# A three-stage layer on Trainium2: new order of the first stage, cross-attention's end, the scan and its tail, and C spread once for both halves of the channels

## The chip, the cores and the metric

The kernel runs on the 8 cores of one Trainium2 chip. The batch of 32 sequences is cut into 8 parts of 4, and the cores don't talk to each other. The metric is the device time of the slowest core, in microseconds. Each core has TensorE (PE, matrix products into PSUM), VectorE (DVE), ScalarE (ACT), GpSimd (POOL, which doesn't read PSUM in this kernel) and SyncE (SP, here only DMA issues). Each of them works through its own list in order; semaphores tie the lists together.

## The reference, cut to what matters

```
x = x + cross_attention(layernorm(x), ctx)   # 16 heads of 128, 4 kv heads, rope, rms norm of q and k
x = x + scan_layer(layernorm(x))             # 256 channels, 16 states
h = layernorm(x); x = h + self_attention(rmsnorm(h)) ; x = x + experts(rmsnorm(x))  # 16 experts, top 6

# the scan layer
dt_low, B, C = split(x @ x_proj.T)           # 128, 16 and 16 columns
dt = softplus(dt_low @ dt_proj.T + b)
for every token l:   h = exp(dt*A) * h + dt*B[l]*x[l]      # h: 256 channels x 16 states
                     y[l] = sum over n of h[:, n] * C[l, n]
out = y + D * x
```
(The last block also adds the normalised h as its residual. All data is float32.)

## The kernel before, in words

A core holds 256 tokens as two tiles of 128 (tile 0, tile 1); each tile is two sequences of 64. The 256 columns are two halves of 128. Weights come as 53 pieces of at most 1024 columns into a ring of 12 slots (class Weights). Each piece is rounded to a high part by ScalarE (round, L112) and the rest is taken by `rest` (L117), on VectorE or on GpSimd; a product of such weights is three passes: high by high, high by low, low by high.

The program is four blocks written out by hand, each with one list for each engine; at the end of a block all engines meet.

**Cross-attention (L303).** Eight steps, one for each kv group and tile, in the order XA_ORDER. A step projects the queries, the context's keys and values and the token's keys and values (for step s + 2), takes the softmax of step s (exps, inverse, normalise), turns the probabilities (p_turn), copies them to SBUF (PT[0] by ScalarE at L495, PT[1] by VectorE), multiplies them with the values, splits the result in a high and a low part (OT) and adds the output product to ACC. T is a ring of two PSUM banks for everything that is turned, J one of two banks for the projections. Ahead of the steps stands a first stage: X and its layer norm, the first weight pieces, the context's split, and the projections of steps 0 and 1. GpSimd does `norms` (rope's sum and the root-mean-square scale) and the low part of every other piece. Lists XA_ROUNDS, XA_DVE_RESTS and XA_POOL_RESTS (L294) say which piece is rounded, and its rest taken, in which step; SA_SPLITS does the same for self-attention. In steps 5 to 7 the scan's inputs for tile 0 (object `first`, class ScanInputs, L160) are woven in.

`keep_warm` issues products of the identity whose result nobody reads.

**Scan (L940).** Sixteen batches q: tile, half of the channels and four states; q and q + 1 are the two halves of the same four states. For each batch ScalarE makes the decays (L1007, four instructions) and, for each second batch, the diagonals of B (L993, four instructions for four states); TensorE makes the input BX by one product of 512 columns (L1090) and spreads C over the partitions (L1099, four products, each batch by itself); VectorE runs the recurrence (L1050) and multiplies the states with C (L1037, cy); GpSimd adds two halves of the states (L1073, cs; the last two batches are done by VectorE, L1042); TensorE adds the rest into Y by the identity (L1106). state, cy and cs are rings of 3, the decays a ring of 5, BX one of 3 banks, CB one of 2. Tile 1's inputs (`second`) are made inside batches 0 to 6. At the end VectorE adds Y to X.

**Self-attention (L1140)** begins with the layer norm's statistics, the two normalised tensors xn and X2, the turning of xn, its high and low parts HT, and only then the first projection. **The experts** follow.

The diff touches cross_attention, selective_scan, the head of self_attention, ScanInputs and Weights.

## Time and profile before

| | |
|---|---|
| runs | 291.82, 292.58, 292.98 us, median 292.58 |
| profiled execution | 291.45 us |
| its span on the slowest core (5) | 289.2 us (285.8 to 289.2 over the cores) |
| TensorE busy | 253.7 us (88%) |
| ScalarE busy | 187.7 us (65%) |
| VectorE busy | 182.5 us (63%) |
| GpSimd busy | 139.4 us (48%) |
| DMA | 27.65 MB, mean 96 GB/s |

An execution's time is a little longer than the span from its first to its last instruction. The page comes from one profiled execution and from its slowest core. A busy TensorE is not TensorE at its peak: products are pipelined and the ends of two that follow each other overlap in the rows. The granted clock is given as a share of 2.4 GHz. The seams on core 5: first stage to 29.5 us, steps 0 to 5 of cross-attention to 91.8, steps 6 and 7 to 111.4, scan to 152.8, self-attention's norm to 157.7, self-attention to 225.8, experts to the end.

### The profile page before, as it was taken

Reading aid. Unit: us, or ns where it says so; the run is one execution under the profiler, and the core shown is the slowest. Engines: PE = TensorE matmul, PEld = TensorE weight load, DVE = VectorE, ACT = ScalarE, POOL = GpSimd, SP = SyncE. Lnnn points to the kernel's source line nnn. Section 1 sums busy time; section 2 is a strip of 40 time slices with the busy share of each in tenths; the row PEclk is TensorE's granted clock in tenths of the full one; section 3 lists DMA queues with packets and bytes.
Section 4 is the critical chain, followed back from the end, with each engine's and each line's share of the span. In section 5 each row is a group of like instructions: output and inputs, shape, how many; then the busy total and the mean of one; then the engine's idle time right before and its main releaser. Section 6 shows DMA issues by size and latency. Waiting matters only on the chain. (4 is left out here: it accounts for less than half of the span.)

```text
span 289.2 us, 5444 instructions; the slowest of 8 cores (285.8 to 289.2 us)
## 1 busy us (share of the span) xinstructions
PE 253.7 (88%) x1801; PEld 224.2 (78%) x1801; DVE 182.5 (63%) x512; ACT 187.7 (65%) x603; POOL 139.4 (48%) x136
## 2 busy tenths in 40 slices
PE   5587798999998796888976999999998799999995
PEld 4475598898887574554555899999998699999994
DVE  2659576786697555578995454445544447878762
ACT  2466998988988366598932465566555378676621
POOL 1275487976877140124430177777566016333332
PEclk9859999999999799899999999999999999999999
DMA  6998265210262022000000201333334406563001
GB/s 146 305 353 290 77 112 161 74 73 4 73 219 75 0 74 75 0 0 0 3 0 1 75 0 37 117 124 109 111 109 123 152 9 204 174 200 128 0 3 36
DMA packets 9531, 27.65 MB, mean 96 GB/s; under 512 B 1040, under 2 KB 2320, under 8 KB 9408
## 3 DMA queue, kind: packets, MB, share of 16 engines
q1 hardware_dynamic: 9024, 26.16, 28.3%
q0 software_dynamic: 336, 1.08, 2.2%
q8 instruction: 15, 0.25, 0.3%
q14 instruction: 12, 0.10, 0.1%
q10 hardware_dynamic: 144, 0.07, 0.1%
HBM read 27.82 MB, written 0.26 MB: 97 GB/s over the span
## 5 line engine op out<-in xcount | busy, mean ns | idle before, releaser
L117 POOL TENSOR_TENSOR w_low<-w_raw,w_high 128x1024 fp32r<-128x1024 f32 (+1 forms) x24 | 58.7, 2445 | 13.1 <-ACT w_high L112 12.7
L112 ACT ACTIVATE w_high<-w_raw 128x1024 fp32r<-128x1024 f32 (+1 forms) x53 | 49.5, 946 | 4.3 <-DMA w_raw<-w_attn_dram 4.3
L1575 POOL TENSOR_TENSOR me_HH<-me_hw,me_HH 128x256 fp32r<-128x256 f32 x25 | 19.1, 762 | 38.6 <-ACT me_HH L1483 38.6
L117 DVE TENSOR_TENSOR w_low<-w_raw,w_high 128x768 fp32r<-128x768 f32 (+1 forms) x29 | 33.4, 1152 | 5.6 <-ACT w_high L112 5.6
L128 PE MATMUL sa_J<-sa_HT,w_high 128*128 128x256 f32 x128 | 24.7, 291 | 0.9 <-DVE sa_HT L1290 0.9
L1322 POOL TENSOR_TENSOR sa_PR<-sa_PR,sa_rinv 128x256 f32<-128x256 f32 x16 | 9.8, 613 | 31.9 <-DVE sa_rinv L1267 31.9
L1073 POOL TENSOR_TENSOR ss_cs<-ss_cy 128x256 f32<-128x256 f32 x14 | 10.2, 725 | 30.4 <-DVE ss_cy L1037 30.4
L1050 DVE TENSOR_TENSOR_SCAN ss_state<-ss_decay,ss_BX 128x512 f32<-128x512 f32 x16 | 19.4, 1214 | 7.0 <-ACT ss_decay L1007 5.5
L128 PE MATMUL me_ACC<-w_high,me_HH 128*128 128x256 f32 x100 | 22.2, 284 | 0.1
L128 PE MATMUL xa_J<-w_high,xa_XT 128*128 128x256 f32 (+1 forms) x60 | 19.9, 384 | 1.8 <-DVE xa_XT L560 1.1
L128 PEld LDWEIGHTS sa_J<-sa_HT,w_high 128*128 128x128 f32 x128 | 19.5, 189 | 1.1 <-DVE sa_HT L1290 1.1
L1477 ACT ACTIVATE me_sg<-me_G 128x256 f32<-128x256 f32 x25 | 9.5, 382 | 15.4 <-PE me_G L128 15.3
L1218 ACT ACTIVATE sa_PR<-sa_MS,sa_nmax 128x128 f32<-128x128 f32 x32 | 12.6, 396 | 10.4 <-DVE sa_nmax L1262 10.4
L1007 ACT ACTIVATE ss_decay<-si_dt,A 128x126 f32<-128x126 f32 x64 | 19.4, 386 | 0.0
L128 PE MATMUL me_G<-me_HT,w_high 128*128 128x256 f32 x100 | 18.8, 281 | 0.4 <-ACT me_sg L1477 0.4
L1090 PE MATMUL ss_BX<-ss_on_diagonal,ss_UT 128*128 128x512 f32 x32 | 17.5, 640 | 1.5 <-ACT ss_UT L274 1.5
L128 PE MATMUL me_U<-me_HT,w_high 128*128 128x256 f32 x100 | 18.6, 279 | 0.0
L128 PE MATMUL sa_J<-sa_HT,w_low 128*128 128x256 f32 x64 | 17.9, 280 | 0.0
L128 PEld LDWEIGHTS me_ACC<-w_high,me_HH 128*128 128x128 f32 x100 | 17.1, 189 | 0.8 <-POOL me_HH L1575 0.5
L416 ACT ACTIVATE xa_sq<-xa_J 128x128 f32<-128x128 f32 x56 | 14.7, 282 | 3.5 <-DVE xa_t L571 1.7
L1262 DVE CUSTOM_DVE_ANT_0 sa_MS<-sa_S,smask 128x128 f32<-128x128 f32 x32 | 8.0, 288 | 14.0 <-PE sa_S L1353 14.0
L1243 ACT ACTIVATE sa_OT<-sa_PO 128x256 fp32r<-128x256 f32 x16 | 6.1, 383 | 16.3 <-PE sa_PO L1397 16.2
(247 smaller groups left out, 805.9 us busy)
## 6 DMA issues: line engine op xcount, KB each, us to landing
w_raw<-w_attn_dram SPq DMA_DIRECT2D x28, 512.0 KB, 5.3
w_raw<-w_moe_dram SPq DMA_DIRECT2D x25, 384.0 KB, 3.2
sel_bc<-sel_bc_dram POOLq DMA_DIRECT2D x1, 768.0 KB, 9.1
xa_ctx_raw<-ctxT_dram SPq DMA_DIRECT2D x2, 256.0 KB, 9.4
plain<-plain_dram SPq DMA_DIRECT2D x1, 324.0 KB, 16.8
X<-x_dram SPq DMA_DIRECT2D x2, 128.0 KB, 6.6
xa_tab<-rope_norm_dram SPq DMA_DIRECT2D x1, 256.0 KB, 8.2
out_dram<-X SPq DMA_DIRECT2D x1, 256.0 KB, 2.2
```

What stands on the lines that cost most here:

```text
L112: act.activation(self.part(HI, j), self.raw(j), ACT.Copy).then_inc(self.rounded, 1)
L117: engine.tensor_tensor(self.part(LO, j), self.raw(j), self.part(HI, j), ALU.subtract).then_inc(self.ready(j)[0], 1)
L128: last = pe.matmul(out, lhs(a), rhs(b), start=start and (a, b) == THREE[0], stop=stop and (a, b) == THREE[-1], **kw)
L416: return act.activation(sq[:, head, :], src, ACT.Square, scale=HD ** -0.5, accum_out=ss[s % 2][:, head, :])
L1007: last = act.activation(decay[q % DECAY_RING][:, m, :, 1:], inputs[t].dt[:, half, :].rearrange("p (b l) -> p b l", l=LEN)[:, :, 1:], ACT.E ...
L1050: dve.tensor_tensor_scan(state[q % RING][:].rearrange("p m t -> p (m t)"), decay[q % DECAY_RING][:].rearrange("p m b l -> p (m b l)"), BX[ ...
L1073: pool.tensor_tensor(cs[q % RING][:], cy[q % RING][:, 0:2, :], cy[q % RING][:, 2:4, :], ALU.add).then_inc(cs_full, 1)
L1090: pe.matmul(BX[q % BB_RING][:, :], UT[t][:, half, :], on_diagonal[t][:, states[0]:states[0] + WIDE, :], start=True, stop=True).then_inc(bx ...
L1218: last = act.activation(PR[h % 2][:, t, :], MS[h % 2][:, t, :], ACT.Exp, bias=nmax[h % 2][:, t:t + 1], scale=-1.0, accum_out=rsum[h % 2][: ...
L1322: pool.tensor_tensor(PR[h % 2][:], PR[h % 2][:], rinv[h % 2][:, :, None].broadcast_to([P, NT, P]), ALU.mult).then_inc(pr_full, 1)
L1477: act.activation(sg[i % 2][:], G[i % 2][:, 0:TOKENS], ACT.Silu).then_inc(sg_full, 1)
L1575: pool.tensor_tensor(HH[i % 2][:, LO], hw[i % 2][:], HH[i % 2][:, HI], ALU.subtract).then_inc(hh_full, 1)
```

## The change

First stage: the kv piece 1 is loaded ahead of the rope tables, the mask from SP's queue after the second context load; the rests of pieces 1 and 3 are cut in two halves of columns, one for GpSimd and one for VectorE; the rope weights are made by GpSimd, and the scale -HD ** -0.5 goes into q_copy; step 0's scores and softmax come ahead of the projections of step 1; the warming products are 3, 6 and 4, and 2 before the first scores. Steps: the second rounding of a step comes after the copy of the probabilities; OT has two buffers. The last two steps have lists of their own (last_two). The class ScanAhead holds the scan's first buffers, so that input 0 and decays 0 are made in cross-attention. In the scan GpSimd makes the diagonals and the products with C of batches 2, 6, 10 and 12 from a copy in SBUF that ScalarE makes; C is spread once for q and q + 1; X is added into Y by TensorE; the last batch isn't summed in halves but product by product, in two parts. The norm of tile 0 is made by ScalarE beside the last batches, that of tile 1 right after, and the turned and split inputs are ready when self-attention begins. Pieces 18 and 20 are rounded and split in self-attention's heads 0 and 1 in addition.

```diff
+    def rest_half(self, engine, j, source):
+        at = slice(source * PIECE // 2, (source + 1) * PIECE // 2)
+        engine.wait_ge(self.rounded, j + 1)
+        engine.tensor_tensor(self.part(LO, j)[:, at], self.raw(j)[:, at], self.part(HI, j)[:, at],
+                             ALU.subtract).then_inc((self.ready_pool, self.ready_dve)[source], 1)
...
-XA_ROUNDS = [([5, 6], [7]), ([8, 9], []), ([10, 11], []), ([12, 13], []), ([14, 15], []), ([16, 17], []), ([18], []), ([], [])]
-XA_DVE_RESTS = [[4], [6], [8], [10], [12], [14], [16], []]
-XA_POOL_RESTS = [[5], [7], [9], [11], [13], [15], [17], [18]]
-SA_SPLITS = {h: 19 + h for h in range(HEADS - 1)}
+XA_ROUNDS = [([5], [6], [7]), ([8], [9], []), ([10], [11], []), ([12], [13], []), ([14], [15], []), ([16], [17], [])]
+XA_DVE_RESTS = [[4], [6], [8], [10], [12], [14]]
+XA_POOL_RESTS = [5, 7, 9, 11, 13, 15, 16, 17]
+CY_ON_POOL = (2, 6, 10, 12)
+SA_SPLITS = {0: [18], 1: [19, 20], **{h: [19 + h] for h in range(2, HEADS - 1)}}
...
 # cross-attention, SP
+            w.load(sp, 1)
             sp.dma_start(tab[:], d["rope_norm"]).then_inc(tab_in, 16)
-            w.load(sp, 1)
...
 # cross-attention, TensorE
+            def last_two():
+                q_turn(END)
+                k_turn(END)
+                p_turn(END - 1, 0)
+                scores(END)
+                p_turn(END - 1, 1)
+                values(END - 1, 0)
+                values(END - 1, 1)
+                refill(pe, j_use["scan0"], J_act, J_dve)
+                first.turn(pe, scan_banks[0])
+                p_turn(END, 0)
+                p_turn(END, 1)
+                refill(pe, j_use["scan1"], J_act, J_dve)
+                first.project(pe, scan_banks[1])
+                values(END, 0)
+                values(END, 1)
+                first.expand(pe, scan_banks[0])
+                pe.wait_ge(x_full, 1)
+                output(END - 1)
+                output(END)
+                first.turn_u(pe, scan_banks[1])
+                pe.wait_ge(first.xf_full, 2)
+                ahead.make_input(pe, 0)
...
             keep_warm(pe, S[0].rearrange("p a n -> p (a n)"), ident, 3)
             x_turn(0)
-            keep_warm(pe, S[0].rearrange("p a n -> p (a n)"), ident, 5)
+            keep_warm(pe, S[0].rearrange("p a n -> p (a n)"), ident, 6)
             first_query()
+            keep_warm(pe, S[0].rearrange("p a n -> p (a n)"), ident, 4)
             first_context()
             project_kv(0)
             project_q(1)
             q_turn(0)
+            x_turn(1)
+            k_turn(0)
+            keep_warm(pe, S[0].rearrange("p a n -> p (a n)"), ident, 2)
+            scores(0)
             project_context(1)
-            k_turn(0)
             project_kv(1)
-            scores(0)
-            x_turn(1)
-            x_parts(1)
...
 # cross-attention, ScalarE
             def run(s):
                 exps(s, 0)
                 exps(s, 1)
                 normalise(s, 1)
                 for j in XA_ROUNDS[s][0]:
                     w.round(act, j)
+                probabilities(s)
+                for j in XA_ROUNDS[s][1]:
+                    w.round(act, j)
...
 # scan, ScalarE
+            ahead.decays(act, 1, first)
+            second.keep(act, M[0])
+            act.wait_ge(ahead.constants, 4)
+            for q in range(2, Q):
...
+                ahead.decays(act, q, inputs[q // PER_TILE])
+                if q - 2 in CY_ON_POOL:
+                    act.wait_ge(cb_full, (q - 2) // KD + 1)
+                    if before(q - 2):
+                        act.wait_ge(cy_pool, before(q - 2))
+                    act.activation(cb_copy[:], spread_of(q - 2), ACT.Copy).then_inc(cb_copied, 1)
...
+            first_norm()
+            high_inputs(0)
...
 # scan, VectorE
-                if q:
+                if 0 < q < Q - 1 and q - 1 not in CY_ON_POOL:
                     read_out(q - 1)
...
+            last_products()
+            low_inputs(0, 0)
             dve.wait_ge(y_full, Q)
-            dve.tensor_tensor(X[:], Y[:, :, :, :].rearrange("p t k n -> p t (k n)"), X[:], ALU.add)
+            dve.bn_stats(stats[:], y[1]).then_inc(last_full, 1)
...
 # scan, GpSimd
+            groups = {2: 0, 5: 1, 7: 2, 9: 3}
...
             for q in range(ON_POOL):
                 if q == 4:
                     second.step_sizes(pool)
-                pool.wait_ge(cy_full, q + 1)
+                if q in groups:
+                    ahead.diagonals(pool, 1, groups[q], second)
+                if q in CY_ON_POOL:
+                    pool.wait_ge(cb_copied, before(q) + 1)
+                    pool.wait_ge(state_full, q + 1)
+                    if q >= RING:
+                        pool.wait_ge(cs_full, q - RING + 1)
+                    pool.tensor_tensor(cy[q % RING][:], cb_copy[:], state[q % RING][:], ALU.mult).then_inc(cy_pool, 1)
+                pool.wait_ge(*read(q))
...
 # scan, TensorE
+            make_input(1)
+            second.turn(pe, M[0])
+            make_input(2)
             pe.wait_ge(tables["converted_in"], 16 * len(CONVERTED_TABLES))
+            spread_c(0)
+            second.project(pe, M[1])
             for q in range(Q):
...
-                if 2 <= q + 1 < Q:
+                if q + 1 < Q and q % KD == KD - 1:
                     spread_c(q + 1)
...
+            turn(0, first_full, 7)
+            keep_warm(pe, BX[1], ident, 2)
+            add_up(Q - 2)
+            add_up_last()
+            keep_warm(pe, BX[1], ident, 5)
+            turn(1, last_full, 3)
+            keep_warm(pe, BX[1], ident, 2)
...
 # self-attention, VectorE
+            dve.tensor_scalar(X2[:, 0, :], X[:, 0, :], mean0[:], rstd[:, 0:1], ALU.subtract, ALU.mult)
             q_copy(0)
+            dve.wait_ge(norm_full, 4)
+            dve.tensor_scalar(X2[:, 1, :], y1, mv[:, 0:1], rstd[:, 1:2], ALU.subtract, ALU.mult)
             v_copy(0)
+            dve.tensor_copy(X[:, 1, :], y1).then_inc(y_read, 1)
             maxima(0)
```

## Rows read from the trace of the kernel before

**Rows 1.** Busy time by stretch: stretch, length, engines, PEclk, DMA share, GB/s
```profile
14.00:16.00 2.00, 1.68 (x8) 1.38 (x7) 1.28 (x1) 1.71 (x9) 2.00 (x2) 0.50 0.97 338
61.40:71.50 10.10, 9.60 (x68) 8.75 (x67) 7.32 (x24) 8.90 (x35) 7.73 (x7) 1.00 0.15 54
91.80:111.40 19.60, 15.06 (x86) 12.14 (x85) 11.43 (x32) 9.99 (x33) 6.27 (x4) 0.91 0.13 40
0.00:29.50 29.50, 19.50 (x83) 15.77 (x83) 18.14 (x54) 15.53 (x53) 11.93 (x17) 0.83 0.85 268
111.40:152.80 41.40, 33.81 (x190) 19.95 (x190) 32.22 (x51) 31.27 (x108) 11.57 (x16) 0.96 0.05 14
```

**Rows 2.** Timeline of TensorE, first stage: start, length, line, output and inputs, idle before
```profile
13.05 2.05 PE L813 MATMUL xa_J<-w_high,xa_CT 128*128 128x256 f32 x8 [2.54 <-ACT w_high L112]
```

**Rows 3.** Timeline of ScalarE, first stage
```profile
11.85 1.06 ACT L112 ACTIVATE w_high<-w_raw 128x1024 fp32r<-128x1024 f32 x1 [1.29 <-DMA w_raw<-w_attn_dram]
```

**Rows 4.** Timeline of GpSimd, first stage and step 5
```profile
12.99 2.38 POOL L117 TENSOR_TENSOR w_low<-w_raw,w_high 128x1024 fp32r<-128x1024 f32 x1 [10.91 <-ACT w_high L112]
15.33 2.25 POOL L721 TENSOR_TENSOR xa_t<-xa_t 128x512 f32<-128x512 f32 x1
...
86.52 1.26 POOL L721 TENSOR_TENSOR xa_t<-xa_t 128x512 f32<-128x512 f32 x1
```

**Rows 5.** Timeline of TensorE, a middle step and step 6
```profile
65.54 0.63 PE L821 MATMUL xa_T<-ident,xa_qn 128*128 128x128 f32 x4 [0.50 <-ACT xa_PT L495]
...
95.70 0.63 PE L821 MATMUL xa_T<-ident,xa_qn 128*128 128x128 f32 x4 [1.52 <-ACT xa_PT L495]
```

**Rows 6.** Timeline of ScalarE, a middle step and step 6
```profile
63.14 1.99 ACT L112 ACTIVATE w_high<-w_raw 128x1024 fp32r<-128x1024 f32 x2
...
96.36 0.60 ACT L459 ACTIVATE xa_QT<-xa_T 128x512 f32<-128x512 f32 x1 [0.81 <-PE xa_T L821]
```

**Rows 7.** Timeline of VectorE, step 6
```profile
93.69 2.62 DVE L117 TENSOR_TENSOR w_low<-w_raw,w_high 128x1024 fp32r<-128x1024 f32 x1
```

**Rows 8.** Groups by line, 111.4 to 157.8: busy us, mean ns, idle before
```profile
L1050 DVE TENSOR_TENSOR_SCAN ss_state<-ss_decay,ss_BX 128x512 f32<-128x512 f32 x16 | 19.4, 1214 | 7.0 <-ACT ss_decay L1007 5.5 <-PE ss_BX L1090 1.4
L1007 ACT ACTIVATE ss_decay<-si_dt,A 128x126 f32<-128x126 f32 x64 | 19.4, 386 | 0.0
...
L1037 DVE TENSOR_TENSOR ss_cy<-ss_CB,ss_state 128x512 f32<-128x512 f32 x16 | 10.7, 666 | 0.0
L1073 POOL TENSOR_TENSOR ss_cs<-ss_cy 128x256 f32<-128x256 f32 x14 | 10.2, 725 | 30.4 <-DVE ss_cy L1037 30.4
L993 ACT ACTIVATE ss_on_diagonal<-ident,si_BT 128x128 f32<-128x128 f32 x32 | 10.1, 388 | 2.4 <-PEq L310 2.4
```

**Rows 9.** Timeline of TensorE, scan and self-attention's start
```profile
117.90 1.88 PE L1090 MATMUL ss_BX<-ss_on_diagonal,ss_UT 128*128 128x512 f32 x4
...
139.40 0.40 PE L1099 MATMUL ss_CB<-si_BC,sel_bc 96*128 96x128 bf16 x4
139.63 0.66 PE L1106 MATMUL ss_Y<-ident,ss_cs 128*128 128x128 f32 x4
140.13 1.02 PE L1090 MATMUL ss_BX<-ss_on_diagonal,ss_UT 128*128 128x512 f32 x2
...
157.77 0.50 PE L128 MATMUL sa_J<-sa_HT,w_high 128*128 128x256 f32 x2 [0.95 <-DVE sa_HT L1290]
```

**Rows 10.** Timeline of VectorE, scan
```profile
115.25 1.22 DVE L1050 TENSOR_TENSOR_SCAN ss_state<-ss_decay,ss_BX 128x512 f32<-128x512 f32 x1 [1.39 <-PE ss_BX L1090]
118.88 1.22 DVE L1050 TENSOR_TENSOR_SCAN ss_state<-ss_decay,ss_BX 128x512 f32<-128x512 f32 x1 [2.41 <-ACT ss_decay L1007]
120.02 0.67 DVE L1037 TENSOR_TENSOR ss_cy<-ss_CB,ss_state 128x512 f32<-128x512 f32 x1
120.60 1.21 DVE L1050 TENSOR_TENSOR_SCAN ss_state<-ss_decay,ss_BX 128x512 f32<-128x512 f32 x1
...
150.13 0.68 DVE L1037 TENSOR_TENSOR ss_cy<-ss_CB,ss_state 128x512 f32<-128x512 f32 x1
```

739 lines of the change are left out of this document (437 added, 302 removed).

## The prediction

> **What bounds the kernel now.** I read the busy time by stage first, then the timelines of each engine at the stages' seams, then the grouped instructions of the scan. The profiled execution took 291.45 us and its span is 289.2; 2.2 us lie around the span. The median of the runs shown is 292.58, 1.13 above the profiled one. The sum below is made on 291.45 and moved up by 1.13 at the end.
>
> There is no single bound. The first stage takes 29.5 us with TensorE busy for 19.5 of them, at a mean granted clock of 0.83; from 14 to 16 us the granted clock is 0.50, the 1.2 GHz level [rows 1]. Before that TensorE had stood idle for 2.54 us, waiting for ScalarE's rounding of the second weight piece [rows 2], which itself had waited 1.29 us for its DMA [rows 3]. A middle step of cross-attention takes 10.1 us, with TensorE busy for 9.60 and ScalarE for 8.90 [rows 1]. The last two steps take 19.6 us (91.8 to 111.4) with TensorE busy for 15.06 at clock 0.91, ScalarE for 9.99 and VectorE for 11.43: nothing is full there, it is one chain of waits [rows 1, 5]. The scan's block takes 41.4 us with TensorE 33.81, VectorE 32.22, ScalarE 31.27 and GpSimd 11.57 [rows 1]. Self-attention and the experts (131.5 us from 157.7 on) are hardly touched.
>
> **First stage and step 0.** The kv piece goes ahead of the 256 KB rope tables; at the 338 GB/s of that stretch [rows 1] that is 0.75 us earlier, and ScalarE was waiting for it [rows 3]. The low part of that piece, 2.38 us on GpSimd, is cut in halves: the half that the context product needs takes VectorE about 0.6 us. So the third pass of that product can start some 1.7 us earlier. Ten more warming products stand before that place (6 and 4 instead of 5), where the 2.54 us of idle were [rows 2]; if they hold the clock, this comes back: a mean of 0.83 is 0.17 lost, so 0.34 of 29.5 us, or 10 us, ran at half clock; with TensorE busy for two thirds of them (19.5 of 29.5) 6.6 us of products would take 3.3. The rope weights (six short instructions) leave VectorE for GpSimd, which sat idle until 12.99 [rows 4]. Step 0's softmax is moved ahead of step 1's last projections; it is the wait that fills step 0. Upper bound: 0.75 + 1.7 + 3.3 = 5.75. Lower: 0.75, the load alone. I take 4.5, nearer the top, since all three act on the same chain and TensorE's 10 us of idle leave room.
>
> **Steps 1 to 5.** TensorE idles 0.50 us in each, waiting for the copy of the probabilities (L495) [rows 5], which stands behind two roundings of together 1.99 us on ScalarE [rows 6]. One rounding now comes after it. If nothing else is late, 5 x 0.5 = 2.5; if the idle goes to the next wait, 0. ScalarE's list is as long as before and it has 1.2 us free per step, so I take 1.5.
>
> **The last two steps.** Now step 7's scores come after step 6's values and its softmax runs alone: TensorE waits 1.52 us for a copy [rows 5] and VectorE's low part of a weight piece takes 2.62 us there [rows 7]. After the change q, k and scores of step 7 precede step 6's values, the output buffer is doubled, that low part goes to GpSimd and one rounding (L112) into self-attention. TensorE's idle is 19.6 - 15.06 = 4.5 us. Added at the end are a copy of u, one input product (1.02 us, [rows 9]), four decays (a group of 64 has a mean of 386 ns each, [rows 8]) and tile 1's moments, partly beside the output product: about 2 us. Bounds: -2 (all added, nothing hidden) to +4.8 (all idle gone, the clock's 0.09 x 19.6 = 1.8 back less 1.5 of the added work). Following the instructions one by one from the last output product before 91.8 I come to 15.2 us instead of 19.6, a gain of 4.4; I take 3.8 for hops I left out.
>
> **Scan, and its tail.** From the block's start at 111.4 the first scan starts at 115.25, 3.85 later; the last product with C ends at 150.81; TensorE's first product of self-attention starts at 157.77 [rows 9, 10]. Together 46.4 us. VectorE's pace is 1.14 for a scan and 0.58 for a product, 1.72 a batch (118.88, 120.02, 120.60) [rows 10]; 16 of them are 27.5. The rest of the 35.6 between first scan and last product is 5.6 of waits before scans (7.0 less the 1.39 before the first), 5.5 of them for ScalarE's decays [rows 8, 10], a sum of two halves (0.4) and 2.1 of work for tile 1's inputs.
> What each engine has to do afterwards:
> - VectorE: 27.5 less four products given to GpSimd (2.3), plus 2.1: 27.3.
> - TensorE: per batch it now has C 0.23, the sums 0.50 (139.40, 139.63, 140.13) and the input product, whose two (four records) take 1.88 where one takes 1.02, so 0.86 each [rows 9]: 1.59 of 1.72, close behind VectorE. Afterwards C is spread for 8 pairs (1.8, half of before), 15 input products (12.9), 15 sums of 0.50 and a last one of four products (8.5), 16 short products for inputs and skip at half a sum each, 0.25 (4.0), and X by the identity, 256 columns for each tile (0.9): 28.1.
> - ScalarE: 31.3 less the diagonals (10.1) and four decays (1.5), plus four copies of C like the 0.60 of L459 [rows 6, 8]: 22.1. This is what ends the 5.5 of waits.
> - GpSimd: 15 sums of 0.72 (10.8), two step-size instructions (1.4), four products and six diagonals of 512 columns. An add of 512 columns took 1.26 alone [rows 4], so 12.6 for ten: 24.8.
> The wait at the block's start goes too: input 0 and decay 0 are there, only the normalising (0.4) is ahead of the first scan. Following the four queues batch by batch I find the last half product ready at 28.7 after the block's start; TensorE is late next, since the input products stand behind sums that wait for GpSimd. The tail is then 4.9 instead of 7.0: no sum by VectorE (0.4), no X + Y (0.7, 512 columns like L1037's product), statistics and normalising for one tile, not two (0.35 each), no second block entry before them (0.3, an estimate); against it one more TensorE sum. So 33.6 instead of 46.4, a gain of 12.8. Four engines at 22 to 28 of 28.7 will not mesh so well: upper 13.4 (no wait left), lower 7.2 (as many waits as now, 5.6). I take 11.3.
>
> GpSimd's price is the open one. Its sums took 725 ns on average although VectorE was at work nearly all the time [rows 8], but the same add of 512 columns that takes 1.26 took 2.25 beside VectorE's low part of a weight piece, and that low part took 2.62 beside GpSimd's [rows 4, 7]. The Trainium skill speaks against moving work this way: its page "Perfetto Trace Analysis", Optimizing Scalar/DVE Operations, says that because the two engines share a read port, moving operations between them may not help. The Trainium skill, "SBUF — State Buffer", Who interferes with whom, is narrower: a VectorE instruction with at most one input in SBUF does not contend. By that rule, with scan and product each reading one operand from PSUM, the trace's two kinds of rows agree. By the broad warning the time would be that of the third rival.
>
> **Self-attention.** VectorE has 0.4 more before the first maxima (tile 1's X is copied out), and GpSimd and ScalarE get two more weight pieces. GpSimd's is 2.38 [rows 4]: between 0, if TensorE's queue hides it, and 2.4. I take -0.7.
>
> Sum: 4.5 + 1.5 + 3.8 + 11.3 - 0.7 = 20.4; 291.45 - 20.4 = 271.05, and with 1.13 **272.2 us**.
>
> **Rivals.**
> 1. GpSimd becomes the scan's bound. Its ten 512-column instructions cost 2.25, not 1.26: 24.8 + 9.9 = 34.7, or 6.6 above TensorE's 28.1, of which the allowance of 1.5 is already in. For it: the 2.25 [rows 4]. Against: 725 ns for its sums beside scans [rows 8]. 272.2 + 5.1 = 277.3.
> 2. The clock falls all the same. The piece still comes late, the idle before L813 stays near 1 us or more, and the thin stretch at the end falls as now (0.91). Lost: 2.5 of the 4.5, and 1.2 of the 3.8: 275.9. For it: 0.50 came after idle of this length [rows 1, 2]. Against: the added products stand just there.
> 3. Slower: GpSimd and VectorE take turns throughout the scan. Then 24.8 + 27.3 = 52.1 stands where I have 28.7: 23.4 more, less the 1.5 allowed, and 272.2 + 21.9 = 294.1. It turns the sign once some 21 of GpSimd's 24.8 us stand beside an idle VectorE. Against: in before GpSimd's 11.57 and VectorE's 32.22 make 43.8 in a stage of 41.4 [rows 1], so they did overlap.
> 4. Spreading C once is no gain by itself: it frees 1.8 us of TensorE but holds a bank for two batches. If TensorE is never the last, those 1.8 are worth 0; this is within the scan's bounds.
>
> **Chances.** Forecast 0.60 (its own range 267 to 276), rival 1 0.15, rival 2 0.19, rival 3 0.04, and 0.02 for gains that cancel within 0.5% (what a measurement of this kernel tells from no change). Faster by over 0.5%: 0.94; within: 0.02; slower: 0.04. The range reaches from all upper bounds together, 5.75 + 2.5 + 4.8 + 13.4 - 0.4 = 26, so 266, to rival 1 with half of rival 2, 280.
>
> **What would show it.** First stage: clock 1.00 from 10 to 24 us and the third query projection 4 to 5 us earlier. Steps: no idle for L495's successor, pitch 9.7 to 9.8. End: 15 to 16 us between the last output product of step 5 and the block's end. Scan: first scan within 1 us of the block's start, waits for decays gone, GpSimd's 512-column products near 1.26. Tail: 5 us from last product to self-attention. I am wrong if GpSimd's products take 2 us or more, if VectorE waits over 5 us before scans, or if the clock is 0.50 in the first 20 us.

## The result and the profile after

The changed kernel takes 271.27 us (median of 4 runs, 271.01 to 272.16). The kernel before, run beside it on the same chip, takes 292.58 (median of three, 291.82 to 292.98). The ratio is 0.928, with a 95% interval of 0.925 to 0.932: 21 us, or 7.2%, gained. Four executions in a slower state of the chip (one of the kernel before at 306.45 us and one at 293.62, and one each of two experiments below, 276.85 and 296.30) are left out of every time and ratio. The prediction was 272.2. The profiled execution took 271.01 us, its span is 268.7, so 2.3 us lie around it, as before (2.2).

The busy time of each engine by stage, for the kernel after on its slowest core (stretch, length, busy time of PE, PEld, DVE, ACT and POOL with counts, granted clock, DMA share, GB/s):

```profile
0.00:26.40 26.40, 19.61 (x104) 16.89 (x104) 16.89 (x51) 16.82 (x60) 13.06 (x22) 0.94 0.90 278
16.00:18.00 2.00, 1.62 (x4) 1.36 (x5) 1.95 (x7) 1.45 (x4) 1.85 (x2) 0.54 1.02 342
18.00:20.00 2.00, 2.00 (x10) 1.60 (x10) 1.12 (x3) 0.04 (x1) 1.86 (x4) 0.61 1.08 340
56.70:66.40 9.70, 9.70 (x68) 8.83 (x67) 7.36 (x24) 8.78 (x35) 7.70 (x6) 1.00 0.19 57
86.10:101.80 15.70, 14.22 (x91) 11.53 (x89) 10.04 (x35) 10.91 (x38) 8.46 (x6) 1.00 0.14 50
101.80:129.20 27.40, 26.32 (x151) 17.53 (x150) 26.26 (x33) 24.97 (x85) 23.31 (x30) 1.00 0.07 22
135.20:139.00 3.80, 3.79 (x19) 3.80 (x20) 1.29 (x3) 0.87 (x3) 0.00 (x0) 0.56 0.01 2
```

They answer to [rows 1]. The middle step is 9.7 long and full where it was 10.1 with 0.5 of idle. The last two steps of cross-attention are 15.7 where they were 19.6, at clock 1.00 instead of 0.91. The scan's 27.4 us now hold four engines that are busy for 23.3 to 26.3 of them; before, GpSimd worked 11.57 of 41.4 [rows 1]. In two stretches the granted clock is down to 0.54 to 0.61, so mostly at the lower level of 0.50: 16 to 20 us, and the start of self-attention.

Where the time came from, seam by seam on the two slowest cores (core 5 before, core 1 after):

| stretch | before | after | gain | forecast |
|---|---|---|---|---|
| first stage and step 0, to step 1's first product | 40.9 | 37.3 | 3.6 | 4.5 |
| steps 1 to 5 | 50.9 | 48.8 | 2.1 | 1.5 |
| last two steps | 19.6 | 15.7 | 3.9 | 3.8 |
| scan and tail, to self-attention's first product | 46.4 | 33.4 | 13.0 | 11.3 |
| self-attention | 68.0 | 70.5 | -2.5 | -0.7 |
| experts | 63.4 | 63.0 | 0.4 | 0 |

TensorE's timeline after in the first stage, and the same stretch on ScalarE, VectorE and GpSimd (start, length, line, output and inputs, idle before):

```profile
11.57 1.19 PE L989 MATMUL xa_J<-w_high,xa_CT 128*128 128x256 f32 x8 [0.46 <-ACT w_high L112]
...
14.10 0.36 PE L140 MATMUL xa_J<-w_high,ai_HT 128*128 128x256 f32 x1 [0.86 <-DVE xa_t L710]
...
16.38 0.76 PE L140 MATMUL xa_J<-w_high,ai_HT 128*128 128x512 f32 x1 [1.34 <-DVE xa_t L722]
...
26.40 0.47 PE L140 MATMUL xa_J<-w_high,ai_HT 128*128 128x512 f32 x1
...
10.37 1.06 ACT L112 ACTIVATE w_high<-w_raw 128x1024 fp32r<-128x1024 f32 x1 [1.45 <-DMA w_raw<-w_attn_dram]
...
11.46 0.69 DVE L123 TENSOR_TENSOR w_low<-w_raw,w_high 128x512 fp32r<-128x512 f32 x1 [1.82 <-ACT w_high L112]
...
14.19 1.23 DVE L117 TENSOR_TENSOR w_low<-w_raw,w_high 128x1024 fp32r<-128x1024 f32 x1 [0.19 <-ACT w_high L112]
...
21.05 1.68 DVE L123 TENSOR_TENSOR w_low<-w_raw,w_high 128x512 fp32r<-128x512 f32 x1
...
11.07 0.45 POOL L872 TENSOR_TENSOR xa_cosw<-xa_tab 128x128 f32<-128x128 f32 x1 [10.16 <-DMA xa_tab<-rope_norm_dram]
11.48 0.85 POOL L873 TENSOR_TENSOR xa_sinw<-xa_tab 128x64 f32<-128x64 f32 x1
12.29 0.32 POOL L874 TENSOR_TENSOR xa_sinw<-xa_tab 128x64 f32<-128x64 f32 x1
...
14.21 1.38 POOL L873 TENSOR_TENSOR xa_sinw<-xa_tab 128x64 f32<-128x64 f32 x1
...
20.92 1.27 POOL L883 TENSOR_TENSOR xa_t<-xa_t 128x512 f32<-128x512 f32 x1
```

The idle of 2.54 us before the context product [rows 2] is 0.46, and the rounding starts at 10.37 instead of 11.85 [rows 3]. But the idle did not vanish: 0.86 and 1.34 us of it stand a little later, and the clock falls right behind them. The product at 14.10 is the first projection of the tile's keys and values, the one at 16.38 the second projection of queries. Each waits for a PSUM bank that VectorE has to read first: L710 is the rotation of the queries, L722 the context's keys times their norm weights. L722 stands in VectorE's list behind the low part of the next weight piece (1.23 us from 14.19) and tile 1's statistics. The third query projection starts at 26.40; before it started at 29.56.

The scan after, grouped by line and form, block start to self-attention (busy us, mean ns, idle before), which answers to [rows 8]:

```profile
L1349 POOL TENSOR_TENSOR ss_cs<-ss_cy 128x256 f32<-128x256 f32 x15 | 10.9, 732 | 3.3 <-DVE ss_cy L1282 3.0
L1305 DVE TENSOR_TENSOR_SCAN ss_state<-ss_decay,sc_BX 128x512 f32<-128x512 f32 x6 | 7.3, 1212 | 0.5 <-PE sc_BX L362 0.4
L1282 DVE TENSOR_TENSOR ss_cy<-ss_CB,ss_state 128x512 f32<-128x512 f32 x11 | 7.2, 666 | 0.0
L370 POOL TENSOR_TENSOR ss_on_diagonal<-ident,si_BT 128x512 f32<-128x512 f32 x6 | 6.2, 1038 | 0.4 <-DVE si_xn L215 0.4
L1345 POOL TENSOR_TENSOR ss_cy<-ss_cb_copy,ss_state 128x512 f32<-128x512 f32 x4 | 5.1, 1271 | 0.0
```

The scans wait about 0.7 us in all where they waited 7.0. Scan and product keep their lengths (1212 and 666 ns) and GpSimd's sums theirs (732 against 725), although GpSimd is now busy twice as long. Its product takes 1.27 and its diagonals 1.04.

The tail and self-attention's start, TensorE:

```profile
131.37 1.28 PE L148 MATMUL sc_BX<-ident 128*128 128x128 f32 x10
133.42 0.33 PE L1365 MATMUL ss_M<-ident,ss_xn 128*128 128x128 f32 x1 [0.77 <-DVE ss_xn L1324]
...
135.21 0.47 PE L140 MATMUL sa_J<-ai_HT,w_high 128*128 128x256 f32 x2 [0.90 <-PEq L1167]
...
135.63 0.62 PE L140 MATMUL sa_J<-ai_HT,w_high 128*128 128x256 f32 x2
```

From the last product with C (130.33) to the first projection it is 4.9 us. Two gaps of 0.77 and 0.90 us lie in this thin stretch, and from 135.5 on a pair of products takes 0.62 where the like takes 0.39 to 0.41 from 139 us on: half clock.

### The profile page after: what moved, and what is told of

Its sections match the earlier page's. It is cut to its first block and busy times, and to the rows that moved or that the text cites. A ratio compares the mean times of both kernels' runs of the same rounds, so it can differ in the third digit from the quotient of the medians.

```text
span 268.7 us, 5429 instructions; the slowest of 8 cores (266.6 to 268.7 us)
## 1 busy us (share of the span) xinstructions
PE 246.8 (92%) x1789; PEld 223.9 (83%) x1789; DVE 176.1 (66%) x497; ACT 183.7 (68%) x589; POOL 157.4 (59%) x159
## 5 line engine op out<-in xcount | busy, mean ns | idle before, releaser
L117 DVE TENSOR_TENSOR w_low<-w_raw,w_high 128x768 fp32r<-128x768 f32 (+1 forms) x27 | 29.2, 1083 | 2.5 <-ACT w_high L112 2.5
L140 PE MATMUL sa_J<-ai_HT,w_high 128*128 128x256 f32 x128 | 25.2, 296 | 0.9 <-PEq L1167 0.9
L140 PE MATMUL xa_J<-w_high,ai_HT 128*128 128x256 f32 (+1 forms) x60 | 19.1, 372 | 2.3 <-DVE xa_t L722 1.3
L140 PEld LDWEIGHTS sa_J<-ai_HT,w_high 128*128 128x128 f32 x128 | 20.1, 195 | 1.1 <-issue 1.1
L140 PE MATMUL sa_J<-ai_HT,w_low 128*128 128x256 f32 x64 | 18.3, 287 | 0.0
L1526 ACT ACTIVATE sa_OT<-bank 128x256 fp32r<-128x256 f32 x16 | 6.1, 383 | 16.0 <-PE bank L1657 16.0
L877 POOL TENSOR_TENSOR xa_qn<-xa_t,xa_rs 128x512 f32<-128x512 f32 (+1 forms) x16 | 14.9, 934 | 3.6 <-ACT xa_rs L517 1.9
L1538 DVE COPY sa_V<-sa_J 128x512 f32<-128x512 f32 x8 | 5.5, 691 | 17.1 <-PE sa_J L140 17.1
L568 ACT ACTIVATE xa_PR<-xa_MS,xa_nmax 128x192 f32<-128x192 f32 x32 | 14.2, 445 | 3.1 <-DVE xa_nmax L752 2.5
L140 PEld LDWEIGHTS me_G<-me_HT,w_high 128*128 128x128 f32 x100 | 15.2, 188 | 0.7 <-ACT me_sg L1738 0.7
```

The costliest lines, as they stand in the source:

```text
L117: engine.tensor_tensor(self.part(LO, j), self.raw(j), self.part(HI, j), ALU.subtract).then_inc(self.ready(j)[0], 1)
L140: last = pe.matmul(out, lhs(a), rhs(b), start=start and (a, b) == THREE[0], stop=stop and (a, b) == THREE[-1], **kw)
L568: act.activation(PR[:, pair, b * KEYS:(b + 1) * KEYS], MS[b][:, pair, :], ACT.Exp, bias=nmax[b][:, pair:pair + 1], scale=-1.0, accum_out=r ...
L877: return pool.tensor_tensor(qn[s % 2][:, heads, :], t1[s % 2][:, heads, :], rs[s % 2][:, heads, None].broadcast_to([P, heads.stop - heads. ...
L1526: act.activation(OT[h % OT_RING][:, HI], PO[:, 0:TOKENS], ACT.Copy).then_inc(ot_hi, 1)
```

## The experiments

A time alone does not tell edits of 1 us apart here, because the kernel's time is that of its slowest core and the cores differ by up to 3 us. So each experiment was read by stretch on all eight cores. The stretches from the third query projection on are the same on nearly every core to 0.1 us, as long as the clock is 1.00. The table gives medians over the cores at full clock (all cores in its first row). Of the changed kernel there are two profiles, the first one and that of the next run; only the three experiments behind it ran beside the changed kernel, the others beside the kernel before alone.

| stretch | before | after | experiment |
|---|---|---|---|
| start to the third query projection, median (latest) | 29.3 (29.7) | 25.9 (26.4), 25.7 (27.2) | rope first 26.2 (28.4); whole low part 26.4 (28.9); as cold as before 26.4 (28.0); last version 25.6 (26.3) |
| projection to first scan | | 76.1 | both roundings first 77.6; scores last 78.5 |
| first scan to self-attention's first product | 41.5 (41.9 over all cores) | 32.7 | VectorE's products 34.1; C each time 34.4; ScalarE's diagonals 37.4 to 37.5; more on GpSimd 39.0 |
| from there to the last turned probabilities of self-attention | 63.55 | 64.5 | even splits 63.65 |

The first row is less firm than the others. The two profiles of the change and those of seven of the experiments have the same first stage. Their medians for the third query projection still lie between 25.7 and 26.4 us, and their latest cores between 26.4 and 28.7. Of these 72 cores 32 kept the clock until then (median 25.6) and 40 did not. A median of 26.4 in an experiment on the first stage is therefore no finding by itself. A steadier measure is the way from the rounding of the first kv piece, which starts when its load has landed, to the third query projection: 15.5 us (15.0 to 15.9) on the 32 cores at full clock.

**The change again, beside the next three experiments.**

> The changed kernel again, as the measure for the others of this chip: 271 to 272 us, ratio 0.928 to the kernel before. Every theory expects the same.

272.33 us, ratio 0.930 (0.925 to 0.934). Six of eight cores stay at 1.00 in the first stage where in the first profile six of eight had fallen, and no core is at half clock at self-attention's start, where four had been. Same program: where the clock falls differs from run to run.

**All products with C on VectorE.**

```diff
-CY_ON_POOL = (2, 6, 10, 12)
+CY_ON_POOL = ()
```

> The changed kernel, but VectorE makes all products with C itself (none on GpSimd, no copies of C). Theory A, VectorE sets the scan's pace: it has 27.3 us of work and gets 4 x 0.58 = 2.3 more, so the time rises by 1.5 to 2.3 us. Theory B, TensorE sets the pace (28.1 us of work, busy for 26.3 of 27.4 in the scan of the changed kernel): VectorE has some 1 us of room, the rise is 0 to 1 us.

274.03 us, ratio 0.936 (0.932 to 0.940), 1.7 above the change beside it. The stretch from first scan to self-attention is 34.1 at full clock instead of 32.7, and on four cores 35.7 with some half clock in the tail. VectorE, 26.8 us from the first scan:

```profile
102.42:129.22 26.80, 25.64 (x146) 16.79 (x144) 26.59 (x36) 22.43 (x81) 16.93 (x21) 1.00 0.08 20
```

VectorE is busy for 26.59 of 26.80: it paces now. In the change it is busy for 26.02 of such 26.80 us, so it had 0.8 of room. Four products of 0.58 are 2.3, of which 1.4 come through: a little under the 1.5 to 2.3 of theory A and over the 0 to 1 of theory B, as both engines stand close to the bound.

**C spread for each batch.**

```diff
-                if q + 1 < Q and q % KD == KD - 1:
+                if q + 1 < Q:
                     spread_c(q + 1)
```

> The changed kernel, but C is spread for each batch by itself again, 16 times instead of 8: 8 x 0.23 = 1.8 us more TensorE work in the scan. Theory B, TensorE sets the pace: the time rises by 1.3 to 1.8 us. Theory A, VectorE sets it: the spreads lie in TensorE's idle time, 0 to 0.4 us.

273.76 us, ratio 0.934 (0.928 to 0.940). The profile is of the execution of 276.85 us, but its scan ran at full clock on every core: the stretch is 34.4, so 1.7 longer, on all eight.

```profile
101.61:128.41 26.80, 26.33 (x168) 17.30 (x167) 24.73 (x31) 23.23 (x80) 21.84 (x25) 1.00 0.06 20
```

The 28 more products with the selector (60 instead of 32 in this stretch) put TensorE at 26.33 and VectorE at only 24.73. So C spread once is worth 1.7 of the 13.0, nearly the 1.8 that it frees. With the run before this gives the slack of each: 0.1 us on TensorE, which is the bound, and 0.9 on VectorE close behind.

**Diagonals on ScalarE again** (all but the first two groups).

```diff
+                if q in (2, 3):
+                    diagonals(0, q)
+                if q in (5, 7, 9, 11):
+                    diagonals(1, (q - 5) // 2)
...
-                if q in groups:
-                    ahead.diagonals(pool, 1, groups[q], second)
```

> The changed kernel, but the six groups of diagonals that GpSimd makes in the scan are made by ScalarE, as before. Theory as in the prediction, ScalarE's diagonals were the cause of the waits for decays: ScalarE gets 6 x 1.17 = 7.0 us more, some 31 us in a scan of 27.4, so the time rises by 3 to 5 us and VectorE's waits for ss_decay come back. Rival, the waits came from the late start and tile 1's inputs: at most 1 us more.

277.53 us, ratio 0.949 (0.944 to 0.954); the stretch is 4.7 longer at full clock, and 5.0 to 5.3 on the cores with some half clock. Groups of that kernel on core 6, at full clock, 26.8 us from its first scan, and the busy times of the same stretch:

```profile
L1248 ACT ACTIVATE ss_on_diagonal<-ident,si_BT 128x128 f32<-128x128 f32 x24 | 7.6, 392 | 0.0
L1316 DVE TENSOR_TENSOR_SCAN ss_state<-ss_decay,sc_BX 128x512 f32<-128x512 f32 x6 | 7.3, 1220 | 3.6 <-PE sc_BX L362 2.5 <-ACT ss_decay L353 0.9
...
101.50:128.30 26.80, 23.17 (x128) 14.67 (x127) 22.70 (x29) 26.66 (x93) 13.36 (x17) 1.00 0.07 20
```

ScalarE is busy for 26.66 of 26.80 us, and TensorE and VectorE for only 23.17 and 22.70: ScalarE paces. Waits before scans return, 3.6 us before these six alone, for inputs that stand behind late diagonals and for decays. Of the edits of the scan that were undone this is the largest, and the prediction named it as what ends the 5.5 us of waits.

**More work on GpSimd.**

```diff
                 if q in groups:
+                    pool.tensor_tensor(waste[groups[q]][:], ident[:, None, :].broadcast_to([P, WIDE, P]), ...)
                     ahead.diagonals(pool, 1, groups[q], second)
+                if q in (4, 8, 11, 13):
+                    pool.tensor_tensor(waste[4 + ...][:], ident[:, None, :].broadcast_to([P, WIDE, P]), ...)
```

> GpSimd gets eight more 512-column instructions in the scan (the size of its diagonals, 1.04 us each) that write into buffers nobody reads, spread behind batches 2 to 13. Theory: GpSimd has slack beside VectorE and TensorE; its 23.3 us of 27.4 become 31.6, above the stretch, so the scan grows by 2.5 to 5 us (34.2 to 37.7 us from the first scan to self-attention's first product instead of 32.7), while its instructions keep the durations they have (1.26 product, 0.72 sum) and VectorE's too. Rival (the two engines get in each other's way in earnest): every added microsecond on GpSimd also stretches VectorE's scans (1.22) and products (0.67), and the stretch grows by 7 us or more. Second rival: no growth over 1 us, since the diagonals have room before they are needed.

278.33 us, ratio 0.954 (0.951 to 0.957). The stretch grows by 6.3 us at full clock (39.0) for 8.3 us added. That is more than the 2.5 to 5 expected and less than the 7 of the rival. The durations decide between them:

```profile
L1353 POOL TENSOR_TENSOR ss_cs<-ss_cy 128x256 f32<-128x256 f32 x11 | 7.9, 724 | 2.0 <-DVE ss_cy L1283 1.8
L1306 DVE TENSOR_TENSOR_SCAN ss_state<-ss_decay,sc_BX 128x512 f32<-128x512 f32 x6 | 7.3, 1220 | 4.1 <-POOL ss_cy L1349 3.2 <-PE sc_BX L362 0.8
L1349 POOL TENSOR_TENSOR ss_cy<-ss_cb_copy,ss_state 128x512 f32<-128x512 f32 x3 | 3.8, 1270 | 0.0
```

Every instruction keeps its length (724, 1220, 1270 ns). VectorE does not slow down; it waits 3.2 us for GpSimd's product, whose state buffer it needs. So GpSimd has only some 2 us of slack, half of what 27.4 - 23.3 says, since, as these waits say, its work is wanted in order and not merely by the end.

**Step 7's scores after step 6's values**, as before the change.

```diff
 # VectorE
+                probabilities(END - 1)
                 maxima(END)
-                probabilities(END - 1)
...
 # TensorE
                 p_turn(END - 1, 0)
-                scores(END)
                 p_turn(END - 1, 1)
                 values(END - 1, 0)
                 values(END - 1, 1)
+                scores(END)
```

> The changed kernel, but step 7's scores and its row maxima come after step 6's values, as before; everything else of the new end stays. Theory as in the prediction, the two softmax chains one after the other were the end's length: the block's end comes 2.5 to 3.8 us later. Rival, the end got shorter by the low parts and roundings that were taken out of it: at most 1 us later.

277.36 us, ratio 0.945 (0.943 to 0.947), the costliest of these edits. At full clock the stretch up to the first scan is 2.5 longer (78.5). On core 1 it is 5.8 longer, and there the clock is low right behind an idle stretch of 1.49 us:

```profile
94.08 0.41 PE L220 MATMUL xa_J<-ident,si_xn 128*128 128x128 f32 x2 [1.49 <-DVE si_xn L215]
...
96.00:106.00 10.00, 10.00 (x51) 8.55 (x50) 4.53 (x10) 3.59 (x12) 3.01 (x3) 0.67 0.03 8
```

Core 2 has the same idle of 1.49 us and stays at 1.00. Before the change the same stage had 0.91 [rows 1]. So the order itself gives 2.5, and the clock that it holds up to another 3.3 on a core where it would fall.

**Both roundings of a middle step at its start.**

```diff
-... ([8], [9], []), ([10], [11], []), ([12], [13], []), ([14], [15], []), ([16], [17], [])]
+... ([8, 9], [], []), ([10, 11], [], []), ([12, 13], [], []), ([14, 15], [], []), ([16, 17], [], [])]
```

> The changed kernel, but in steps 1 to 5 both roundings stand before the copy of the probabilities again. Theory as in the prediction: TensorE waits 0.35 to 0.5 us per step for that copy, 1.7 to 2.5 us in all. Rival, the doubled output buffer shortened the steps: 0 to 0.4 us.

273.97 us, ratio 0.934 (0.931 to 0.938). The stretch to the first scan is 1.5 longer on every core at full clock, just under the 1.7 to 2.5 expected. The idle of [rows 5] is back behind the double rounding of [rows 6], on core 0 as 0.31, 0.48, 0.46 and 0.49 us in steps 1 to 4, and not in step 5:

```profile
61.03 0.63 PE L997 MATMUL sc_BX<-ident,xa_qn 128*128 128x128 f32 x4 [0.46 <-ACT xa_PT L587]
...
58.63 1.99 ACT L112 ACTIVATE w_high<-w_raw 128x1024 fp32r<-128x1024 f32 x2
60.53 0.36 ACT L587 ACTIVATE xa_PT<-sc_BX 128x256 f32<-128x256 f32 x1
```

**The warming products of the first stage as before.**

```diff
-            keep_warm(pe, S[0].rearrange("p a n -> p (a n)"), ident, 6)
+            keep_warm(pe, S[0].rearrange("p a n -> p (a n)"), ident, 5)
             first_query()
-            keep_warm(pe, S[0].rearrange("p a n -> p (a n)"), ident, 4)
...
-            keep_warm(pe, S[0].rearrange("p a n -> p (a n)"), ident, 2)
             scores(0)
```

> The changed kernel with the warming products of the kernel before (3, 5 and none after the first query, none before the first scores). Theory as in the prediction, the half clock was part of the first stage's length: the granted clock falls near 12 us, the third query projection (26.4 us in the changed kernel) comes 1.5 to 3 us later, and so does the end. Rival, the stage is bound by loads, roundings and ropes: the clock falls, but the end moves by 0 to 0.5 us.

273.05 us, ratio 0.931 (0.929 to 0.933). The third query projection starts at 26.4 in the median, which the same first stage as in the change reaches too, and four of eight cores lose the clock, against 40 of 72. On the four that keep it the projection starts at 25.6, as in the change, and 15.4 us behind the rounding instead of 15.5. So the rival holds: no gain of these warming products is shown, and 1.5 to 3 us is excluded.

**The rope tables loaded first again.**

```diff
-            w.load(sp, 1)
             sp.dma_start(tab[:], d["rope_norm"]).then_inc(tab_in, 16)
+            w.load(sp, 1)
```

> One edit of the first stage undone: the 256 KB rope tables are loaded ahead of the first kv piece again. Theory of the prediction: the piece's load bounds the first stage, so the third query projection and everything behind it come 0.75 us later (26.4 to 26.7 us instead of 25.7 to 25.9, medians over the cores). Rival: the rope weights, which GpSimd starts only when the tables land at 11.07 us and for which VectorE waits at 12.64, bound it as much; loading them earlier gives back what the piece loses, and the projection stays within 0.3 us.

271.27 us, ratio 0.928 (0.925 to 0.931): no difference. The projection starts at 26.2 in the median, and at 25.6 on the five cores at full clock, as in the change. But the load's 0.75 us is real: the rounding of the piece starts at 10.9 (median) where it starts at 10.2 in the change. It is given back behind it: on every core at full clock the third query projection comes 14.9 us after that rounding, where the change needs 15.5. With early tables the rope weights are ready before VectorE needs them, and GpSimd comes sooner to its sum for step 0's queries (14.26 on core 1 here, 15.58 on core 7 of the change). So the rival holds: the two loads trade places, and the net is at most 0.1 us.

**The low part of the first kv piece whole on GpSimd again.**

```diff
-            w.rest_half(dve, 1, 1)
...
-            w.rest_half(pool, 1, 0)
+            w.rest(pool, 1)
```

> One edit of the first stage undone: the low part of the first kv piece is made whole on GpSimd again (2.4 us) instead of in halves on VectorE (0.69) and GpSimd (1.27); the context product's third pass waits for it. Theory of the prediction (1.7 us for this edit): the third query projection comes 1.5 to 2.5 us later. Rival: the first stage is bound by the chain of query and key norms, TensorE catches up, and the projection comes 0 to 0.5 later.

272.62 us, ratio 0.933 (0.930 to 0.936). TensorE's timeline of core 3, which kept its clock, and the low part on GpSimd:

```profile
13.64 0.74 PE L988 MATMUL xa_J<-w_low,xa_CT 128*128 128x256 f32 x4 [1.27 <-POOL w_low L117]
...
16.33 0.47 PE L140 MATMUL xa_J<-w_high,ai_HT 128*128 128x512 f32 x1 [1.24 <-DVE xa_t L722]
...
11.20 2.39 POOL L117 TENSOR_TENSOR w_low<-w_raw,w_high 128x1024 fp32r<-128x1024 f32 x1
```

The wait of 1.27 appears, as the prediction's 1.7 had it. But the second query projection still waits for VectorE's L722, and most of the gap has only moved. On the two cores at full clock the third query projection comes 15.9 and 16.0 us after the rounding, against 15.5 in the change: 0.4, near the upper end of the rival. In the median it starts at 26.4, which is within what one and the same first stage shows. Six of eight cores fell in this profile, and the latest starts at 28.9.

**Even splits in self-attention.**

```diff
-SA_SPLITS = {0: [18], 1: [19, 20], **{h: [19 + h] for h in range(2, HEADS - 1)}}
+SA_SPLITS = {h: [18 + h] if h < 8 else [26, 27] if h == 8 else [19 + h] for h in range(HEADS - 1)}
```

> The changed kernel, but self-attention takes weight piece 18 + h in head h up to 8, where two are taken, so that head 1 has one rounding instead of two. Self-attention's head 2 starts 1.0 us later in the changed kernel, right behind head 1's two roundings (1.99 us). Theory, ScalarE's second rounding delays the copy of the keys: the time falls by 0.8 to 1.2 us, if head 8, where TensorE is the bound, can hide it. Rival, the delay comes from elsewhere or moves to head 8: 0.

272.02 us, ratio 0.928 (0.926 to 0.930). By time alone this is no clear gain, but the stretch from self-attention's first product to its last turned probabilities is 63.65 at full clock on every core where the change has 64.5. The kernel before has 63.55. ScalarE after, around head 2, and then TensorE's scores of that head in the change and, in the second fence, with even splits (core 4):

```profile
148.50 1.99 ACT L112 ACTIVATE w_high<-w_raw 128x1024 fp32r<-128x1024 f32 x2
150.40 0.36 ACT L1501 ACTIVATE sa_KT<-sa_J 128x256 f32<-128x256 f32 x1
...
150.86 0.68 PE L1620 MATMUL sa_S<-sa_KT,sa_QT 128*128 128x128 f32 x4 [1.49 <-issue]
```

```profile
148.96 0.68 PE L1620 MATMUL sa_S<-sa_KT,sa_QT 128*128 128x128 f32 x4 [0.55 <-issue]
```

The copy of the keys stands behind two roundings; with one of them the idle is 0.94 shorter. That run also shows a cost outside the change: from there to the end it takes 69.2 to 69.5 us on all its cores, where the change's first profile has 67.4 to 67.7. In the repeated profile of the change it is 69.4 to 69.8 on cores 4 to 7 and 67.3 to 67.9 on cores 0 to 3. Core 4 there, by stretch:

```profile
225.00:235.00 10.00, 10.00 (x78) 10.00 (x77) 7.21 (x14) 5.89 (x13) 3.23 (x5) 0.81 0.60 184
```

TensorE is busy throughout and still gets 0.81, and so it is on cores 5 to 7 (all four have 0.86 over 220 to 240 us), while cores 0 to 3, the other die, stay at 1.00. This is not the fall behind idle of the first stage. The Trainium skill, "TensorE: Matmul & The Clock Gate", Seeing it yourself, tells of a peak-current limiter that takes a whole die to 13/16 of the clock, 0.81, while three or more of its cores run dense products; the trace agrees with the level and with the die. By that rule the other die, which ran the same products, would have been slowed as well; here it was not, and in the first profile of the change neither die was. Nothing was run here to set it off or avoid it. It hides the 0.9 in this run's time.

**Both repairs: even splits and more warming in the gaps.**

```diff
             first_context()
+            keep_warm(pe, S[0].rearrange("p a n -> p (a n)"), ident, 3)
             project_kv(0)
+            keep_warm(pe, S[0].rearrange("p a n -> p (a n)"), ident, 5)
             project_q(1)
...
-            keep_warm(pe, BX[1], ident, 5)
+            keep_warm(pe, BX[1], ident, 8)
             turn(1, last_full, 3)
-            keep_warm(pe, BX[1], ident, 2)
+            keep_warm(pe, BX[1], ident, 5)
```

(and SA_SPLITS as above)

> A version meant to beat the changed kernel. Its first self-attention head splits one weight piece, head 1 one (not two), and two stand at head 8; eight more warming products stand in the first stage (3 ahead of and 5 behind the first keys' projection) and six more in the scan's tail (8 and 5 instead of 5 and 2). From the run with the even splits alone, where the stretch from the first self-attention product to the last transposition took 63.65 us instead of 64.5 on every core at full clock, the splits give 0.9. Theory: the half clock at self-attention's start (7.9 instead of 6.4 us to the first transposition, on 4 of 8 cores of the changed kernel's profile) comes from the thin tail, and the added products keep it at 1.00 on all cores: another 0 to 1.4 on the slowest core, 270 to 271 where the changed kernel has 272.3, ratio to before 0.921 to 0.926. Rival: the clock falls on some cores whatever is added, as in the first stage, and the added products only delay TensorE: from 271.4 to 272.5.

269.31 us, 5 runs (268.37 to 270.31), ratio 0.922 (0.919 to 0.925). It beats the change, by some 2 us: 0.922 against 0.928 and 0.930, and the lowest time of any kernel here. The change did not run beside it, and the intervals touch (0.919 to 0.925 against 0.925 to 0.932), but 0.9 of the 2 us is seen by stretch on every core (63.65 against 64.5). Span and mean granted clock of the slowest and the fastest core, of the change and then of this version:

```profile
core 1: 268.7 us, clock 0.987
...
core 7: 266.6 us, clock 1.000
```

```profile
core 2: 266.2 us, clock 1.000
core 3: 265.7 us, clock 0.997
```

No core's clock falls in the first 26 us or at self-attention's start in this profile (of 72 cores with the change's first stage 40 fell there), and the eight spans lie within 0.5 us (265.7 to 266.2) instead of 2.1. Its first stage and its tail with self-attention's start by stretch, and then TensorE's timeline in the first stage, on core 2:

```profile
0.00:26.40 26.40, 19.69 (x120) 16.70 (x121) 16.36 (x51) 16.61 (x61) 13.47 (x22) 1.00 0.90 271
130.00:139.00 9.00, 8.60 (x73) 8.24 (x72) 4.52 (x14) 2.28 (x9) 0.00 (x0) 1.00 0.01 3
```

```profile
13.60 0.83 PE L148 MATMUL xa_S<-ident 128*128 128x128 f32 x6
14.62 0.35 PE L140 MATMUL xa_J<-w_high,ai_HT 128*128 128x256 f32 x1 [0.19 <-DVE xa_t L710]
...
15.38 1.27 PE L148 MATMUL xa_S<-ident 128*128 128x128 f32 x10
16.83 0.47 PE L140 MATMUL xa_J<-w_high,ai_HT 128*128 128x512 f32 x1 [0.18 <-issue]
```

The products that nobody reads fill the two gaps of 0.86 and 1.34, and cost nothing: the third query projection comes 15.4 us after the rounding, as on a core of the change at full clock, and starts at 25.6 in the median and at 26.3 at the latest. It is one profile of this version, and its other executions show that the clock does not hold every time. Over its five executions the mean clock of 9 of 40 cores is below 0.995 (in one of them on all four cores of a die, at 0.988 to 0.989), over eight executions of the change that of 50 of 64. Where it fell in them no profile shows. What the fill in the first stage and that in the tail are worth each was not run apart.

## Why the prediction held, and where it did not

The sum of the stages was 20.4 us, and 20.5 was measured between the two slowest cores. That it is so close is in part luck: against the forecast the stages came out at -0.9, +0.6, +0.1, +1.7, -1.8 and +0.4, and these misses cancel.

**Last two steps, 3.8 forecast, 3.9 measured.** The walk of 15.2 came out at 15.7, at clock 1.00. Before, three cores kept the clock here too (2, 4 and 7): from the end of step 5's output product to the scan's first product they took 18.6 us where core 5 took 20.1. So 1.5 of the 3.9 is the clock (1.8 forecast), and 2.4 is left for the order. The run with the late scores, at 2.5, carries all of that.

**Steps 1 to 5, 1.5 forecast, 2.1 measured.** The idle before these copies on core 5 was 0.75, 0.34, 0.50 and 0.48 us in steps 1 to 4 and none in step 5, together 2.1, and none of it is left: TensorE is busy for 48.84 of the 48.90 us. So all of it was recovered, where the prediction allowed for some to move to the next wait. Undoing the late rounding brings 1.5 back.

**Scan and tail, 11.3 forecast, 13.0 measured: a term of the sum was mis-sized.** The demands were nearly right: VectorE 27.3 forecast (26.3 measured up to the last scan, and its last products behind it), TensorE 28.1 (26.3), GpSimd 24.8 (23.3), with its product at 1.27 and its sums at 0.73; ScalarE's was low (22.1 forecast, 25.0 busy), without harm. The walk through the four queues gave 28.7 to the last half product and 4.9 for the tail; measured are 28.5 and 4.9 (the forecast of the tail names one more TensorE sum that its 4.9 leaves out). By part, the 13.0 are 3.2 before the first scan (3.85, now 0.7), 7.7 between it and the last product (35.6, now 27.8) and 2.1 in the tail. The three edits undone alone cost 1.4, 1.7 and 4.7, together 7.8, and so account for the middle part. The early first input and the new tail were not run alone; their 3.2 and 2.1 are read from the rows. What failed is the allowance of 1.5 for "Four engines at 22 to 28 of 28.7 will not mesh so well": the scans waited 0.7 us in all. That they mesh because decays, inputs and sums have buffers ahead of them is argued, not shown. Yet there is next to nothing left: added to VectorE, TensorE or GpSimd, work comes through for 1.4 of 2.3, 1.7 of 1.8 and 6.3 of 8.3 us.

**First stage and step 0, 4.5 forecast, 3.6 measured, and for other reasons than given.** The forecast named 0.75 for the load, 1.7 for the halved low part and up to 3.3 for the clock. Undone one at a time these were worth at most 0.1, about 0.4 and nothing that can be told from 0. The step that failed is that "all three act on the same chain". They do act on the context product, which starts 1.5 earlier; but what counts next is the second query projection at 16.4. It waits for a bank that VectorE frees, and VectorE's list holds the rotation, which waits for GpSimd's rope weights (0.50 before 12.64), and the low part of the next weight piece ahead of that. Early rope tables make up what a late piece costs. The sign that the prediction gave, a third query projection 4 to 5 us earlier, was missed too: it is 3.2 on the slowest cores, 3.3 median against median. If the three add up, over 2 us of that must be in what is left, the new place of step 0's scores ahead of step 1's context products and the rope weights moved to GpSimd. That is by subtraction; neither was run alone, nor were the three undone together, so it is argued, not shown.

**The clock.** The forecast held "1.00 from 10 to 24 us", and made clock 0.50 in the first 20 us a mark of being wrong. On the slowest core it was 0.54 and 0.61 between 16 and 20, so by its own mark this part was wrong. This part of rival 2 came true, at a smaller price than its 2.5. The 72 cores with this first stage tell it: from the second to the third query projection the 32 at full clock take 9.5 us, 32 with one fall 10.0 and the 8 with the longest fall 10.5. These 8 start the third projection at 27.2 to 28.7, 2.3 later in the median than those at full clock; 1.0 of it is the clock. The rest was there before: on all eight the third rounding had waited for its weight piece's DMA (0.3 to 1.6 us) and started at 13.3 to 14.2 instead of 12.8. So the late load comes first, and the longer fall goes with it. In the last two steps the clock held. The Trainium skill, "TensorE: Matmul & The Clock Gate", Part 1: The HAM clock gate, What's actually happening, says that the number of products that run cold differs from run to run of the same kernel. The traces agree, and they show it between cores too: under one program six of eight fell in one profile and two of eight in the next.

**Self-attention, -0.7 forecast, -2.5 measured: mis-sized, as two costs were not seen.** At full clock the change costs 1.0 in this stage (63.55, now 64.5), and the second rounding of head 1, on ScalarE, is 0.9 of it. The prediction priced GpSimd's second low part (2.4, at 0 to 2.4), and that one was hidden; ScalarE's rounding beside it, standing ahead of a copy that TensorE waits for, is the very pattern of [rows 5] and [rows 6]. The other 1.4 is the half clock from 135 to 139, on four of eight cores, the slowest among them. It was new: the tail was shortened, but its idle of 0.77 and 0.90 stayed in it.

**The rivals.** Rival 1 (2.25 for GpSimd's wide instructions) and rival 3 (turns) both rested on two engines in each other's way. GpSimd's 23.3 and VectorE's 26.3 us stand in 27.4, with no instruction over 1% longer than before. The low part of a weight piece, with both inputs in SBUF, is again the exception, and the rows of the first stage show how: the instruction that began first kept its length, and the other was done only after it. VectorE's half began at 11.46 and took 0.69, and GpSimd's product of 64 columns, begun at 11.48, took 0.85 instead of 0.32. At 14.19 the same pair gave 1.23 and 1.38. At 20.92 GpSimd's sum was first and kept its 1.27, and VectorE's half, begun at 21.05, took 1.68. This is the line that the Trainium skill, "SBUF — State Buffer", Who interferes with whom, draws: two inputs from SBUF contend, one does not. The broad warning of the Trainium skill's page "Perfetto Trace Analysis", Optimizing Scalar/DVE Operations, does not hold for this scan; moving four products to GpSimd gained 1.4. Rival 4, that C spread once is worth 0, is refuted: 1.7.

## What to carry to other kernels

Price work moved between VectorE and GpSimd by where its operands lie: with one of VectorE's operands in PSUM the two ran side by side at full speed; with both in SBUF whichever began second took 2.4 times as long (VectorE) or more (GpSimd). Walk the queues instruction by instruction: here the two walks missed by 0.5 and 0.2 us, while the larger misses were an allowance set on top of one of them and places where no walk was made, at a stage's edge where one more rounding stood ahead of a copy. Measure an edit of 0.5 us from an event that it cannot move, and know first how far the same code differs from itself. And since the time is that of the slowest core, read the granted clock on every core: the same thin stretches cost nothing on some cores and 0.5 to 3.3 us on others. Products that nobody reads, put exactly into those gaps, levelled all eight in the one profile, and made falls rarer, not impossible, in the other executions.
